# Order of the first loads, of the first tiles' normalising and of the fc1 load in a metaformer layer

## The edit

The weights of the first group's q and k come as two DMAs, each second on its queue behind one x tile, and each product waits for its own. Tiles 0 and 1 are normalised right behind tile 1's statistics; each later tile t is normalised behind the statistics of tile t + 2, as before. TensorE makes the first q and k products ahead of tile 2's transpose, and makes the transposes and idle-time products (`keep_awake`) in another order. `fc1` is loaded to another place (columns of `attn_t` in place of `attn`), behind the first k stacks; GpSimd's work on it goes from ahead of the steps and step 0 to steps 9 and 10, and the first load of attention output waits for it. The second group's weights are loaded between the stacks of heads 1 and 2, the first group's v weights behind the weights of the projection. VectorE sums the projection's weights before the low part of k's second half, not after it.

```diff
@@ -69,7 +69,7 @@
 
 LOGIT_BANKS = (SIDE_BANK, AV_BANK)
 
-WARM = (12, 4, 6)
+WARM = (12, 2, 5, 3)
 
 QK0 = (("q", 0), ("k", 0), ("k", 1), ("q", 1))
 
@@ -268,7 +268,7 @@
 
         attn_flat = attn[:, :, :].rearrange("p r n -> p (r n)")
         xn = attn_flat[:, 0:TT * DIM].rearrange("p (t c) -> p t c", c=DIM)
-        fc1_raw = attn_flat[:, TT * DIM:TT * DIM + FF]
+        fc1_raw = attn_t[:, :, :].rearrange("p g n -> p (g n)")[:, CH:CH + FF]
         hidden_s = attn_flat[:, 0:HIDDEN * CH].rearrange("p (f n) -> p f n", n=CH)
         w_work = attn_flat[:, 0:3 * TOK]
         w_blocks = w_work[:, 0:KC * DIM].rearrange("p (k j i) -> p k j i", k=KC, i=KIN)
@@ -300,7 +300,8 @@
 
 
         x_loaded = [sem(f"x_loaded{i}") for i in range(TT)]
-        qk0_in, qkv_in, v_in, fc1_in = sem("qk0_in"), sem("qkv_in"), sem("v_in"), sem("fc1_in")
+        wq_in, wk_in, v_in, fc1_in = sem("wq_in"), sem("wk_in"), sem("v_in"), sem("fc1_in")
+        qkv_in = {g: sem(f"qkv_in{g}") for g in range(1, GROUPS)}
         gp_in, weights_in, t_in = sem("gp_in"), sem("weights_in"), sem("t_in")
         last_attn = [sem(f"last_attn{c}") for c in range(AV_PARTS)]
         last_in, centred_ok, x_part_ok, x_part_step = (
@@ -364,17 +365,17 @@
         def _(sp):
             for t in range(0, TT, 2):
                 sp.dma_start(y[:, t, 0:DIM], x_t[t]).then_inc(x_loaded[t], 16)
+                if t == 0:
+                    sp.dma_start(wqkv[:, 0, 0, :, :], w_qkv[:, 0, 0, :, :]).then_inc(wq_in, 16)
 
             sp.wait_ge(const_ok, 2)
             sp.dma_start(k_st[SPLIT:AUG, :, :].bitcast(F32), ones[:, :]).then_inc(ones_ok, 16)
 
             for t in (TT - 2, TT - 1):
                 sp.wait_ge(x_loaded[t], 16)
-            sp.dma_start(wqkv[:, 0, 2, :, :], w_qkv[:, 0, 2, :, :]).then_inc(v_in, 16)
-            sp.dma_start(fc1_raw, fc1).then_inc(fc1_in, 16)
             sp.dma_start(f2_s[:, :], fc2).then_inc(wproj_in, 16)
             sp.dma_start(wproj[:, :, 0:DIM], w_proj).then_inc(wproj_in, 16)
-            sp.dma_start(wqkv[:, 1, :, :, :], w_qkv[:, 1, :, :, :]).then_inc(qkv_in, 16)
+            sp.dma_start(wqkv[:, 0, 2, :, :], w_qkv[:, 0, 2, :, :]).then_inc(v_in, 16)
 
             def stack(parts, dst, rows, slot, signal, places=range(3)):
 
@@ -421,6 +422,8 @@
 
             def load_attn(hd):
 
+                if hd == 0:
+                    sp.wait_ge(fc1_ok, 3)
                 sp.wait_ge(av_ev, hd + 1)
                 for c in range(BY_HAND * P // AV_W if hd == HEADS - 1 else 0, AV_PARTS):
                     sp.dma_start(attn_t[rows_of(hd), hd // HG, c * AV_W:(c + 1) * AV_W],
@@ -453,10 +456,12 @@
             stack((k_hi, k_lo, k_hi), k_st, rows_of(0), 0, first_in, (0,))
             sp.wait_ge(qk0_lo, qk0_count("k", 1))
             stack((k_hi, k_lo, k_hi), k_st, rows_of(0), 0, first_in, (1,))
+            sp.dma_start(fc1_raw, fc1).then_inc(fc1_in, 16)
             stack_first_q(1, stacked[0])
-            for hd in (1, 2):
-                stack_both(hd)
-            sp.dma_start(wqkv[:, 2, :, :, :], w_qkv[:, 2, :, :, :]).then_inc(qkv_in, 16)
+            stack_both(1)
+            sp.dma_start(wqkv[:, 1, :, :, :], w_qkv[:, 1, :, :, :]).then_inc(qkv_in[1], 16)
+            stack_both(2)
+            sp.dma_start(wqkv[:, 2, :, :, :], w_qkv[:, 2, :, :, :]).then_inc(qkv_in[2], 16)
             for dst, src in ((w_last[:, 0:DIM], w_proj_last), (p1_s[:, :, :], p1),
                              (p2_s[:, :], p2_blocks), (p2_row[:, :], p2)):
                 sp.dma_start(dst, src).then_inc(weights_in, 16)
@@ -516,12 +521,9 @@
                                    ALU.pow).then_inc(x_rstd_ok, 1)
 
 
-            pool.wait_ge(fc1_in, 16)
-            pool.tensor_copy(fc1_s[:, :], fc1_raw).then_inc(fc1_ok, 1)
-            pool.wait_ge(fc1_ok, 1)
             def rest_of_fc1(r):
                 rows_r = slice(KRON * r, KRON * (r + 1))
-                pool.tensor_tensor(fc1_s[rows_r, :], attn_flat[rows_r, TT * DIM:TT * DIM + FF],
+                pool.tensor_tensor(fc1_s[rows_r, :], fc1_raw[rows_r, :],
                                    fc1_s[rows_r, :].bitcast(F32), ALU.subtract).then_inc(fc1_ok, 1)
 
 
@@ -648,11 +650,14 @@
                 if s == 0:
                     pool.wait_ge(g_rec, 1)
                     weigh_g(0, slice(0, NT // 2))
-                    pool.wait_ge(g_ok, 1)
+                if s == FC1_AT:
+                    pool.wait_ge(fc1_in, 16)
+                    pool.tensor_copy(fc1_s[:, :], fc1_raw).then_inc(fc1_ok, 1)
+                    pool.wait_ge(fc1_ok, 1)
                     rest_of_fc1(1)
                     pool.wait_ge(fc1_ok, 2)
-                if s == FC1_AT:
-                    pool.wait_ge(lse_ok, 1)
+                if s == FC1_AT + 1:
+                    pool.wait_ge(split_hi, splits[0])
                     rest_of_fc1(3)
                     pool.wait_ge(fc1_ok, 3)
                 if s in GW_ADD:
@@ -694,11 +699,10 @@
 
         @block.scalar
         def _(act):
-            for t in (1, 3):
+            for t in range(1, TT, 2):
                 act.dma_start(y[:, t, 0:DIM], x_t[t]).then_inc(x_loaded[t], 16)
-            act.dma_start(wqkv[:, 0, 0:2, :, :], w_qkv[:, 0, 0:2, :, :]).then_inc(qk0_in, 16)
-            for t in (5, 7):
-                act.dma_start(y[:, t, 0:DIM], x_t[t]).then_inc(x_loaded[t], 16)
+                if t == 1:
+                    act.dma_start(wqkv[:, 0, 1, :, :], w_qkv[:, 0, 1, :, :]).then_inc(wk_in, 16)
             act.dma_start(tpar[:, 0:1], t_param).then_inc(t_in, 16)
             act.dma_start(gpb[:, :, :], gp_blocks).then_inc(gp_in, 16)
             act.preload_act_table_set("natural_log_exp_and_others")
@@ -722,12 +726,13 @@
                 act.wait_ge(qk0_lo, qk0_count("q", half))
                 act.mul(q_src[:, half * CH:(half + 1) * CH], ps[:, qk0_bank("q", half), :], SCALE).then_inc(q0_whole, 1)
 
-            for t in range(TT - 2):
+            for t in range(4):
                 take_x(t)
             take_qk0("q", 0)
-            take_x(TT - 2)
+            take_x(4)
             take_qk0("k", 0)
-            take_x(TT - 1)
+            for t in range(5, TT):
+                take_x(t)
             take_q0_whole(0)
             act.wait_ge(t_dve, 1)
             act.activation(tpar[:, 2:3], tpar[:, 1:2], ACT.Exp).then_inc(t_exp, 1)
@@ -792,9 +797,6 @@
 
                     act.wait_ge(wide_ok, 1)
                     act.wait_ge(xt_mm, TT)
-                if j == 3:
-
-                    act.wait_ge(fc1_ok, 3)
                 if j >= RING:
                     act.wait_ge(av_mm, j - RING + 1)
                 act.activation(attn[:, j % RING, :], wide(st_bank(j)), ACT.Exp).then_inc(st_exp, 1)
@@ -879,8 +881,8 @@
 
             def qk0(what, first):
 
-                if what == "q" and first == 0:
-                    pe.wait_ge(qk0_in, 16)
+                if first == 0:
+                    pe.wait_ge(wq_in if what == "q" else wk_in, 16)
                 pe.wait_ge(xt_ok, first + 2)
                 tok, at = slice(first * P, (first + 2) * P), first * P % CH
                 for k in range(KC):
@@ -895,18 +897,20 @@
                 for _ in range(n):
                     pe.matmul(ps[:, TT - 1, 0:P], ident[:, :], ident[:, :], start=True, stop=True)
 
-            for t, n in enumerate(WARM):
-                keep_awake(n)
+            for t in range(2):
+                keep_awake(WARM[t])
                 transpose_x(t)
+            keep_awake(WARM[2])
             qk0("q", 0)
             qk0("k", 0)
+            transpose_x(2)
             transpose_x(3)
+            keep_awake(WARM[3])
+            qk0("q", 2)
             transpose_x(4)
-            qk0("q", 2)
-            transpose_x(5)
             qk0("k", 2)
-            transpose_x(6)
-            transpose_x(7)
+            for t in (5, 6, 7):
+                transpose_x(t)
             qk0("k", 4)
             qk0("k", 6)
 
@@ -935,7 +939,7 @@
                         pe.wait_ge(freed(turn), turns_before(turn))
                 if what in ("q", "k"):
                     if (what, part, piece) == ("q", 0, 0):
-                        pe.wait_ge(qkv_in, 16 * g)
+                        pe.wait_ge(qkv_in[g], 16)
 
                     w = CH // 2
                     for i in range(2 * KC * piece // pieces, 2 * KC * (piece + 1) // pieces):
@@ -1224,10 +1228,13 @@
             for t in range(TT):
                 dve.wait_ge(x_loaded[t], 16)
                 mark(dve.bn_stats(x_stats_s[:, t, 0:6], y[:, t, 0:DIM]))
-                if t >= 2:
+                if t >= 4:
                     norm_x(t - 2)
                 settle()
                 dve.bn_aggr(x_stats_s[:, t, 6:8], x_stats_s[:, t, 0:6]).then_inc(x_stat, 1)
+                if t == 1:
+                    norm_x(0)
+                    norm_x(1)
             norm_x(TT - 2)
             norm_x(TT - 1)
             dve.wait_ge(t_in, 16)
@@ -1266,19 +1273,20 @@
                 dve.wait_ge(logit0_mm, part + 1)
```

(15 more changed lines are left out.)

## The computation

```python
# per core: x is 1024 tokens x 384; 12 heads of 32; all float32
x1  = ln(x)                                   # eps 1e-6
q, k, v = split(x1 @ W_qkv)                   # 384 x 1152
attn = softmax(q @ k.T * 32**-0.5)            # per head, 1024 x 1024
gw   = softmax(q @ gp_w.T / softplus(t))      # per head, 1024 x 20
attn = attn * (gw @ gw.T)
attn = attn / (attn.sum(axis=2, keepdims=True) + 1e-8)   # over the queries
x  = x + (attn @ v) @ W_proj
x  = x + gelu(ln(x) @ kron(fc_1, fc_2).T) @ kron(proj_1, proj_2).T
```

## The kernel as it stood

| | before |
|---|---|
| time, median of 2 runs (lowest, highest) | 330.5 us (329.59, 331.42) |
| the profiled execution | 330.56 us |
| its span, slowest core (all: 325.1 to 328.7) | 328.7 us |
| PE busy | 313.0 us (95%) |
| DVE busy | 272.3 us (83%) |
| ACT busy | 254.8 us (78%) |
| POOL busy | 174.7 us (53%) |
| DMA queue q1 (SyncE's) | 26.16 MB, 32.4% of 16 engines |
| DMA queue q10 (ScalarE's) | 1.43 MB, 1.6% |

### Its profile

The page is one execution under the profiler, slowest core; times in us unless marked ns, Lnnn a source line. Parts: engine busy times, 40 slices in busy tenths (PEclk is TensorE's granted clock), DMA queues, the critical chain, the costliest instruction groups (busy, mean ns, idle before and its releaser), DMA issues.

```text
span 328.7 us, 6249 instructions; the slowest of 8 cores (325.1 to 328.7 us)
## 1 busy us (share of the span) xinstructions
PE 313.0 (95%) x2035; PEld 206.0 (63%) x2035; DVE 272.3 (83%) x519; ACT 254.8 (78%) x395; POOL 174.7 (53%) x394
## 2 busy tenths in 40 slices
PE   6999878999999999999999999999999999999895
PEld 6888756575766657675766665756656555554572
DVE  2749977988999999889889899899999996566953
ACT  1246888798889989888987989899998996652682
POOL 4567745466664765348566656744533545551400
PEclk9999998999999999999999999999999999999999
DMA  7775795042037341710600824047031040000013
GB/s 183 188 210 134 199 222 115 0 106 58 3 87 169 77 97 41 171 39 1 145 16 1 189 71 99 25 115 171 12 89 26 4 107 9 16 0 14 1 50 144
DMA packets 14434, 27.99 MB, mean 85 GB/s; under 512 B 4418, under 2 KB 9186, under 8 KB 14402
## 3 DMA queue, kind: packets, MB, share of 16 engines
q1 hardware_dynamic: 13346, 26.16, 32.4%
q10 hardware_dynamic: 1056, 1.43, 1.6%
HBM read 5.44 MB, written 1.57 MB: 21 GB/s over the span
## 4 chain that ended last, share of the span: by engine, by line
PE 69%; DVE 13%; issue 7%; ACT 5%; DMA 3%; SPq 2%; POOL 1%; DVEq 0%; ACTq 0%; POOLq 0%
PE ps L1019 12%; PE ps L1038 12%; PE ps L1068 12%; PE ps L1000 11%; DVE neg_s L1314 7%; PE ps L944 5%; PE ps L952 3%; DVE attn L1328 3%; PE ps L887 3%; PE ps L1136 2%; DMA y<-x 2%; PE ps L1148 2%; ACT neg_s L811 2%; PE ps L979 2%; PE ps L1106 1%
## 5 line engine op out<-in xcount | busy, mean ns | idle before, releaser
L1328 DVE CUSTOM_DVE_ANT_0 attn<-ps,attn 128x1024 f32<-128x1024 f32 x96 | 117.2, 1221 | 29.2 <-PE ps L1038 26.9
L811 ACT ACTIVATE neg_s<-neg_s,neg_max 128x1024 f32<-128x1024 f32 x96 | 110.5, 1151 | 24.5 <-DVE neg_s L1314 22.5
L1314 DVE TENSOR_SCALAR_CACHE_REDUCE neg_s<-ps 128x1024 f32<-128x1024 f32 x96 | 116.2, 1215 | 0.9 <-PE ps L1000 0.8
L800 ACT ACTIVATE attn<-ps 128x1024 f32<-128x1024 f32 x96 | 97.6, 1016 | 10.8 <-PE ps L1019 10.3
L637 POOL TENSOR_TENSOR crec<-csum,minus_one 128x1 f32<-128x1 f32 x95 | 52.1, 548 | 69.6 <-DVE csum L1328 69.3
L1038 PE MATMUL ps<-gb_st,ga_st 96*128 96x512 f32 x192 | 71.2, 452 | 0.9 <-DVE csum L1328 0.8
L1000 PE MATMUL ps<-k_st,q_st 96*128 96x512 f32 x192 | 65.2, 423 | 3.1 <-DVE neg_s L1314 2.7
L1019 PE MATMUL ps<-q_st,k_st 98*128 98x512 f32 x192 | 63.5, 411 | 2.9 <-DVE csum L1328 1.5
L1068 PE MATMUL ps<-attn,vc 128*32 128x256 f32 x768 | 51.8, 385 | 0.2 <-POOL vc L646 0.2
L1000 PEld LDWEIGHTS ps<-k_st,q_st 96*128 96x128 f32 x192 | 31.5, 188 | 24.0 <-DVE neg_s L1314 19.9
L1019 PEld LDWEIGHTS ps<-q_st,k_st 98*128 98x128 f32 x192 | 34.0, 190 | 19.2 <-ACT attn L800 8.7
(11 more groups left out here) (131 smaller groups left out, 335.6 us busy)
## 6 DMA issues: line engine op xcount, KB each, us to landing
ga_st<-g_hi SPq DMA_DIRECT2D x24, 128.0 KB, 2.3
gb_st<-g_hi SPq DMA_DIRECT2D x24, 128.0 KB, 2.3
k_st<-k_hi SPq DMA_DIRECT2D x23, 128.0 KB, 2.3
q_st<-q_hi SPq DMA_DIRECT2D x22, 128.0 KB, 2.3
k_st<-k_lo SPq DMA_DIRECT2D x12, 128.0 KB, 2.4
ga_st<-g_lo SPq DMA_DIRECT2D x12, 128.0 KB, 2.4
gb_st<-g_lo SPq DMA_DIRECT2D x12, 128.0 KB, 2.3
attn_t<-o_s SPq DMA_DIRECT2D x47, 32.0 KB, 1.9
```

Source lines behind the costliest of these rows:

```text
L800: act.activation(attn[:, j % RING, :], wide(st_bank(j)), ACT.Exp).then_inc(st_exp, 1)
L811: act.activation(neg_s[:, s % COPIES, :], neg_s[:, s % COPIES, :], ACT.Exp, bias=neg_max[:, s:s + 1], scale=-1.0, accum_out=row_sum[:, s:s ...
L1314: dve.tensor_scalar(neg_s[:, s % COPIES, :], wide(s_bank(s)), -1.0, 3.4e38, ALU.mult, ALU.min, accum_out=neg_max[:, s:s + 1]).then_inc(s_m ...
L1328: dve.tensor_tensor_reduce(a, wide(gg_bank(j)), a, 1.0, 1e-8, ALU.mult, ALU.add, csum[:, j:j + 1]).then_inc(a_ok, 1)
```

## Forecast, written ahead of the run

It took the first q and k products, then the log-sum rows' landing, as gates, and the rest as bound by VectorE and ScalarE. Sum: 330.5 - 1.1 + 0.3 = 329.7 us, 80% range 328.0 to 331.6 us.

## Measured

The kernel now needs 1.1% more time.

| | before | after |
|---|---|---|
| time, median | 330.63 us (20 runs) | 335.49 us (21 runs) |
| ratio to before | | 1.0111, 95% interval [1.0077, 1.0145] |
| the profiled execution | 330.56 us | 336.0 us |
| its span, slowest core | 328.7 us | 334.2 us |
| spans of the eight cores | 325.1 to 328.7 us | 325.4 to 334.2 us |

A forecast was written before the change was run, and what follows sets the result against it.

The forecast's parts named there:

- the strongest way to the other side: Added 576 KB finds no free DMA time, delays log-sum rows 2.5 us, keeps clock low longer: 332 us; no separate chance given.
- The first products start earlier: Front of the kernel: second q product starts at 13.6 to 14 us instead of 15.12 us.
- The gain at the first scores: After the first k products: k product that ended at 21.65 us, and the first scores, come 0.9 to 1.3 us sooner.
- I expect 0 to 0.8 us of the gain to go there: At the log-sum rows' landing, 47.75 us before: the later 576 KB load takes back 0 to 0.8 us, summed as 0.3.
- The gate: Second gate the gain must pass: log-sum rows' landing at 47.75 us, 3.31 us after their issue, in the kernel before.
- the fall to 0.72: TensorE's clock in the 6 us stretch of the log-sum rows' landing before, with TensorE busy 4.85 us of it.
- its rival: The 576 KB load delays the log-sum rows and keeps the clock low longer: 332 us, slower within 2%; no separate chance.
- the rest of the kernel only shifts: Beyond the log-sum gate: the rest, bound by VectorE and ScalarE, only shifts; no size of its own.
- GpSimd's fc1 work moves to where it idles: On GpSimd: the moved fc1 work falls into its idle time; no term in the sum.

## Afterwards

### Why the prediction was wrong

The prediction was 329.7 us and the kernel is 1.1% slower than before: the direction was wrong, and the cause is the one that stood there as the strongest way to the other side: the moved load finds no free DMA time, holds back the small rows behind it, and keeps TensorE's clock low. The main cause is the 576 KB load of the second group's q, k and v weights, moved from 13.4 us to about 31 us. With this load alone put back the kernel took 0.9953 [0.9915, 0.9992] of the time before, against 1.0111 [1.0077, 1.0145] for the whole change; with this move alone in the kernel before it was 1.013 [1.001, 1.025].

Point by point:

- **The first products start earlier: right, a little over-sized.** The second q product was forecast at 13.6 to 14 us in place of 15.12 us, held by tile 3's normalising at 12.20 us, and came at 13.8 us with tile 3's at 12.19 us. The gain at the first scores was forecast at 0.9 to 1.3 us (15.12 less 13.6 to 14 us, less 0.34 us for a transpose, is 0.8 to 1.2 us: a slip of 0.1 us); it was 0.70 us on the slowest core and 0.8 us in the mean of the eight (25.43 to 24.61 us). Of the 1.3 us gained at the second q product, about 0.6 us went again ahead of the last k products: the copies of the last tiles now wait behind ScalarE's own copy of k (0.58 us, from 17.04 us), and TensorE waits for them.
- **"I expect 0 to 0.8 us of the gain to go there": the step that failed.** The gate is the landing of the first head's log-sum rows (the logarithms of its softmax sums, two DMAs of 4 KB), for which the first transposed scores wait. The sum put 0.3 us there; it was 1.9 us in the mean of the cores. All of the gain went, and more: those scores started at 47.73 us and not at 46.61 us, 1.1 us later, although the first scores had been 0.8 us earlier. TensorE waited for the rows on eight cores (0.66 to 3.18 us) in place of four (up to 1.09 us). With the load put back they started at 45.45 us in the mean.
- **Why it failed: an average of free DMA time was taken for room.** The DMA engines had 0.28 of 34 to 40 us free, 1.7 us, and the load needs about 2.5 us: by these two numbers alone 0.8 us was missing. The 0.28 was the slowest core's; on the other seven the same stretch was already 0.78 to 0.92 full, which leaves 0.5 to 1.3 us. Half of the 1.7 us, too, was no empty queue: between 37 and 38 us the share was 0.15, although another load of 576 KB, issued at 35.94 us, was under way and landed 5.7 us after its issue. Why the engines moved so little there is open, but it can't be counted as room. What is put in at 31 us moves everything behind it. From 28 to 48 us the DMA share went from 0.82 to 0.95 in the mean of the cores, and on the slowest it was 1.00 and 1.06 from 34 to 46 us: no gap was left to catch up in. So the 4 KB rows, issued 0.35 us earlier there, landed 4.37 us after their issue, up to 5.6 us on other cores. The cores also differ: of the eight, one waited 0.66 us and another 3.18 us, and the slowest sets the time.
- **The clock was seen and left out of the sum.** The prediction named the fall to 0.72 before, but priced it in its rival alone, at 332 us, and its step that the rest of the kernel only shifts fails with it. Before, the granted clock from 48 to 62 us was under 1.00 on three cores of eight; after, on seven, and on two of them 0.50 throughout, the lower of the two levels (1.2 and 2.4 GHz). In the timed executions of the changed kernel a core whose mean clock is 1.00 has a span of about 325 us, one at 0.995 about 328 us, at 0.99 about 330 us, and at 0.974 some 334 us. A wait of 2 to 3 us, with the clock behind it, can therefore go with a span 9 us longer. With TensorE kept busy through the wait, by 4.6 us of products that nothing uses, every core stayed at 1.00 and the slowest had 329.5 us in place of 334.2 us, though its transposed scores started 1.6 us later still; that kernel took 1.0059 [1.0025, 1.0093] of the time before. The Trainium skill, page "TensorE: Matmul & The Clock Gate", section "What's actually happening", says that the clock gate is set by how busy TensorE has been of late, with these two levels; these rows, at 0.50 behind the wait and at 1.00 where it was filled, agree.
- **"GpSimd's fc1 work moves to where it idles": right.** It ran from 41.15 to 49.65 us (1.46 and twice 3.48 us), and the next work there, at 50.78 us, was held by a k stack's DMA, not by it, as on the other seven cores.
- **What the prediction didn't ask: what fc1's late load brings.** It was passed over. With the second group's weights early it is worth 1.0% (two chips, each against the kernel before on its own); with them late no difference is shown: fc1's load put back alone took 1.0184 [1.0084, 1.0283] against 1.0111 [1.0077, 1.0145]. With both loads early the kernel took 1.0057 [1.0025, 1.0088] of the time before: 2.1 MB of loads stand behind x then, and the last part of the first k stack, issued at 22.17 us on one core, needed 4.22 us to land, for which TensorE waited 1.72 us. The same four loads stood behind x in the kernel before. There, on core 5, that part was issued at 23.01 us and the first scores started at 25.87 us; with both early it was issued at 21.91 us and they started at 25.85 us. So the loads take back what the new front gains. Why the mean of the cores is 0.35 us later still (25.78 against 25.43 us), and how much of the 1.0057 is clock, is not settled: four cores of that run stand at 0.81 from 42 to 50 us whether they waited or not.
- **The queue or the engines: open.** With the two small DMAs moved to ScalarE's empty queue the kernel still took 1.0134 [1.0105, 1.0163]. That fits engines that are busy whatever the queue. The Trainium skill, page "DMA: Bandwidth & Descriptors", section "Issuing engines are not separate DMA queues", says that DMAs of ScalarE, SyncE and GpSimd run on the same 16 engines and interleave; the ratio agrees, but no profile of that run at its usual time shows the landing, and what the issuing costs ScalarE was not measured apart.

### What to carry to other kernels

Before a load moves, list the small transfers issued behind it that an engine will wait for, and compare how full the DMA engines are between its new place and theirs, slice by slice and on every core, not as an average. Where TensorE waits at such a gate, price the clock too: look at the granted clock behind the wait and at what a core at the lower level loses, since the slowest of eight cores sets the time. When two large loads compete for two gates, try them one at a time: of the four orders tried with the new front, only the second group's weights early and `fc1` late beat the kernel before.

### What the runs showed of the hardware

- A clock that fell could stay down long after the wait: on core 5 of the changed kernel it stood at 0.50 from 48 to 64 us, with TensorE busy in 15.75 of 18 us from 46 us, and in all of the 8 us from 56 to 64 us. On core 0, which waited longer (3.01 us against 1.88 us), it was back at 1.00 by 56 us (us; busy us of PE, PEld, DVE, ACT, POOL; clock, DMA share, GB/s):

```profile
52.00:54.00 2.00, 2.00 (x6) 1.24 (x5) 1.54 (x3) 1.86 (x3) 1.40 (x3) 0.50 0.90 205
54.00:56.00 2.00, 1.43 (x6) 0.86 (x5) 2.00 (x5) 1.05 (x1) 0.24 (x1) 0.99 0.68 156
```

- The wait is not all that decides: with the second group's weights put back to about 14 us, core 2 had no wait at the first transposed scores (44.97 us) and its clock still was 0.76 from 48 to 62 us. It was 1.00 until 50 us and fell behind a wait of 0.53 us for VectorE at 49.64 us; core 6 of the same run waited 0.52 us at the same place and stayed at 1.00. Why is not explained.
- A granted clock between the two levels was seen too: with both loads early, on another chip, cores 0 to 3 stood at 0.81 in each stretch of 2 to 4 us from 42 to 50 us, and the other four at 1.00.
- A product of two 128x128 float32 matrices is recorded as two matmuls, together 0.23 us at full clock (4.63 us for 20).
